# Four changes of order in a fused attention and spiking-FFN kernel: first weight pieces, the wait ahead of the products, two norms and the row maxima

## The diff under test

Four edits. GpSimd issues the loads of the first four pieces of the transposed weight right behind its last cast, ahead of the first pair's sums, and no longer one by one behind those of pairs 1 to 4. The first half of a pair's products waits for the first two of GpSimd's three operations, and the second half, which alone reads the third's result, has a wait of its own for it. Where a block's boundary (`p == 0`) falls on the first of a token block's two norms, VectorE does both norms ahead of the seven sums; before, the second came a pair later and so behind them. The row maxima of both softmaxes are taken one pair earlier, which for the query side is ahead of a boundary's sums (`SQ - 1` is 96, a multiple of 16).

```diff
@@ -586,10 +586,10 @@
                 po.wait_ge(sem["wcast"], DST_FREE[k])
                 po.tensor_copy(pr_dst(16 + k), STG2[i]).then_inc(sem["wcast"], 1)
+            for i in range(4):
+                load_piece(WqkT_d, 0, i)
             for n in range(NP):
                 combos(n)
-                if 1 <= n < 5:
-                    load_piece(WqkT_d, 0, n - 1)
                 if n in (6, 7):
                     load_piece(WqkT_d, 0, 2 * n - 8)
                     load_piece(WqkT_d, 0, 2 * n - 7)
@@ -722,7 +722,7 @@
             def products_a(n):
                 b, p = 2 + n // 16, n % 16
-                pe.wait_ge(sem["cmb"], 3 * n + 3)
+                pe.wait_ge(sem["cmb"], 3 * n + 2)
                 if b == 2:
                     pe.wait_ge(sem["fold"], 4 * (p + 1))
                 h, g = hr(n), gr(n)
@@ -734,6 +734,7 @@
             def products_b(n):
                 p = n % 16
                 h, g = hr(n), gr(n)
+                pe.wait_ge(sem["cmb"], 3 * n + 3)
                 product(n, 3, h[:, 0:128], wblk(p, 1))
                 product(n, 4, h[:, 384:512], wblk(p, 2))
                 product(n, 7, g[:, 512:640], wblk(p, 6))
@@ -1453,8 +1454,9 @@
                 for key in sides(n):
                     side_out(key)
-                if n in NORM_AT:
-                    ln_norm(NORM_AT[n])
+                for k in (n, n + 1) if p == 0 else () if p == 1 else (n,):
+                    if k in NORM_AT:
+                        ln_norm(NORM_AT[k])
                 if b > 2 and p == 0:
                     for i in range(7):
                         acc_add(b - 1, i)
@@ -1468,9 +1470,9 @@
                 if n < 3:
                     fold(13 + n)
-                if n == SQ - 1:
+                if n == SQ - 2:
                     soft_rowmax("q")
-                if n == SK - 1:
+                if n == SK - 2:
                     soft_rowmax("k")
```

## The program it belongs to

```python
xn = _layernorm(x, axis=-1)                      # x: (8, 4096, 1024)
s = attention(xn, Wq, bq, Wqa, bqa, Wk, bk, Wka, bka, Wt, bt)
g = _silu(ffn(xn, W_fc, W_proj))
x = x + s * g

# attention (additive pooling, 16 heads of 64)
mixed_q = hidden_states @ Wq + bq
mixed_k = hidden_states @ Wk + bk
q_w = jax.nn.softmax((mixed_q @ Wqa + bqa) * scale, axis=1)
pooled_q = jnp.einsum('bsh,bshd->bhd', q_w, mixed_q.reshape(b, s, h, dh)).reshape(b, 1, dm)
mixed_qk = mixed_k * pooled_q
k_w = jax.nn.softmax((mixed_qk @ Wka + bka) * scale, axis=1)
pooled_k = jnp.einsum('bsh,bshd->bhd', k_w, mixed_qk.reshape(b, s, h, dh))
wv = pooled_k[:, None, :, :] * mixed_q.reshape(b, s, h, dh)
return wv.reshape(b, s, dm) @ Wt + bt + mixed_q

# ffn: squared ReLU between two projections, then five steps of a spiking neuron
h = jnp.square(jax.nn.relu(jnp.einsum('bsd,fd->bsf', x, W_fc)))
y = jnp.einsum('bsf,df->bsd', h, W_proj)
# mem = 0.9 * mem + y - reset; the output is the share of steps with mem > 1
```

## Baseline

| | |
|---|---|
| median of 3 runs | 1108.71 us (1108.64 to 1109.95) |
| profiled execution, its own time | 1111.99 us |
| span of its slowest core (core 0) | 1110.4 us |
| spans of the other cores | 1101.9 to 1106.5 us |
| mean granted TensorE clock | 0.993 (core 0) to 0.998 |
| TensorE matmul busy | 1072.7 us, 97% |
| GpSimd busy | 586.9 us, 53% |
| VectorE busy | 517.7 us, 47% |
| ScalarE busy | 417.9 us, 38% |
| share of TensorE in the chain that ended last | 84% |

### Profiler output for the unedited kernel

One profiled execution on the slowest core, in us unless ns is written; L12 is line 12 of the kernel. 1 busy time (PEld: TensorE's weight loads), 2 busy tenths in 40 slices (PEclk: granted clock), 3 DMA queues, 4 the chain that ended last, 5 costly groups with the idle time before them and its releaser, 6 DMA issues.

```text
span 1110.4 us, 25211 instructions; the slowest of 8 cores (1101.9 to 1110.4 us)
## 1 busy us (share of the span) xinstructions
PE 1072.7 (97%) x8852; PEld 763.3 (69%) x9000; DVE 517.7 (47%) x785; ACT 417.9 (38%) x748; POOL 586.9 (53%) x780
## 2 busy tenths in 40 slices
PE   6999999999999999999999999999999999999997
PEld 4444476777777777777877777778777777644443
DVE  4464455554635462414242322323244424449998
ACT  2340042445454545434343433343434343352221
POOL 3555367564756564656667754747575758200000
PEclk8999999999999999999999999999999999999999
DMA  8999824142323232221524534424441119929994
GB/s 279 323 339 310 272 45 86 64 137 95 124 84 138 87 134 101 80 84 39 173 88 84 77 139 138 138 64 155 104 99 44 62 30 239 310 92 300 327 348 163
DMA packets 59742, 166.46 MB, mean 150 GB/s; under 512 B 6882, under 2 KB 15202, under 8 KB 59106
## 3 DMA queue, kind: packets, MB, share of 16 engines
q1 hardware_dynamic: 39744, 116.93, 33.0%
q10 hardware_dynamic: 14114, 37.41, 9.0%
q0 software_dynamic: 5760, 10.49, 6.1%
HBM read 137.54 MB, written 37.75 MB: 158 GB/s over the span
## 4 chain that ended last, share of the span: by engine, by line
PE 84%; DVE 6%; issue 5%; DMA 2%; POOL 1%; ACT 1%; DVEq 0%; SPq 0%; ACTq 0%; POOLq 0%
PE PS L691 32%; PE PS L716 16%; PE PS L705 15%; PE PS L917 6%; PE PS L663 5%; PE PS L650 4%; PE PS L885 2%; DVE RT L1395 1%; PE PS L810 1%; DVE SMF L1184 1%; PE PS L801 1%; PE PS L749 1%; DMA XTP<-WqkT 1%; PE PS L641 1%; DMA X<-x 1%
## 5 line engine op out<-in xcount | busy, mean ns | idle before, releaser
L691 PE MATMUL PS<-XNF,AB 128*128 128x256 bf16 x3584 | 428.3, 273 | 0.7
L691 PEld LDWEIGHTS PS<-XNF,AB 128*128 128x128 bf16 x3584 | 351.0, 98 | 89.2 <-issue 1.7
L570 POOL TENSOR_TENSOR RS<-RS 128x256 bf16<-128x256 bf16 x224 | 213.0, 951 | 302.2 <-ACT RS L1034 301.3
L1026 ACT ACTIVATE RT<-PS 128x512 f32<-128x512 f32 x224 | 134.0, 598 | 415.4 <-PE PS L691 407.8
L705 PE MATMUL PS<-AB,RS 128*128 128x256 bf16 x1568 | 245.0, 273 | 3.3 <-POOL RS L572 2.2
L716 PE MATMUL PS<-AB,RS 128*128 128x512 bf16 x765 | 238.7, 380 | 6.1
L705 PEld LDWEIGHTS PS<-AB,RS 128*128 128x128 bf16 x1568 | 143.8, 97 | 39.8 <-issue 5.9
L572 POOL TENSOR_TENSOR RS<-RS 128x256 bf16<-128x256 bf16 x224 | 170.8, 762 | 0.0
L1273 DVE SCALAR_TENSOR_TENSOR CNT<-YS,CNT 128x1024 bf16<-128x1024 f32 x120 | 163.5, 1363 | 5.6
L1034 ACT ACTIVATE RS<-RT 128x512 bf16<-128x512 f32 x224 | 141.1, 630 | 20.5
L571 POOL TENSOR_TENSOR RS<-RS 128x128 bf16<-128x128 bf16 x224 | 133.0, 594 | 0.0
(11 more groups left out here) (150 smaller groups left out, 809.1 us busy)
## 6 DMA issues: line engine op xcount, KB each, us to landing
AB<-Wfc SPq DMA_DIRECT2D x32, 512.0 KB, 12.0
AB<-x SPq DMA_DIRECT2D x32, 512.0 KB, 12.7
out<-AB ACTq DMA_DIRECT2D x31, 512.0 KB, 7.4
X<-x SPq DMA_DIRECT2D x28, 512.0 KB, 3.9
AB<-Wproj SPq DMA_DIRECT2D x26, 512.0 KB, 11.2
XTP<-xtm_scratch SPq DMA_DIRECT2D x44, 256.0 KB, 3.3
XTP<-xn_scratch SPq DMA_DIRECT2D x18, 512.0 KB, 3.3
AB<-xn_scratch SPq DMA_DIRECT2D x16, 512.0 KB, 15.4
```

The lines of the kernel that those rows point to most:

```text
L570: po.tensor_tensor(g[:, 128:384], h[:, 0:256], h[:, 256:512], ALU.add).then_inc(sem["cmb"], 1)
L691: ins = pe.matmul(hbk(("h", n))[:, half * 256:(half + 1) * 256], fc_cols(2 * (n % 16) + half, c), xnf(b)[:, c * 256:(c + 1) * 256], start= ...
L1026: ac.activation(RB, hbk(("h", n)), AF.Relu).then_inc(sem["ha"], 1)
```

## Measured

Run time went down by 0.76%.

The changed kernel takes 1100.83 us (median), the kernel before 1109.84 us beside it on the same chip. The ratio of their times is 0.9924, with a 95% interval of 0.9907 to 0.9941: 8.4 us less (6.5 to 10.3 us). The two medians are over all seven runs of each kernel, some of them slow at a lower granted clock on some cores, and the ratio compares the fast runs alone. The profiled execution took 1099.63 us; its cores span 1094.6 to 1098.1 us, against 1101.9 to 1110.4 us before.

A forecast was written before the change was run, and what follows sets the result against it. TensorE was taken as the bound, each removed wait saving its own length: 2.6 (norms) + 1.2 (maxima) + 1.9 (third operation) + 0.6 (pair 0) = 6.3 us. From 1108.7 us that gives 1102.4 us, range 1099.8 to 1106.2.

The forecast's parts named there:

- GpSimd's third operation: Products in three places wait 2.2 us for an operation the first half doesn't read; some 1.9 us go.
- Norms and maxima: Transposes' two waits of 1.3 us for a norm go, 2.6 us; the transposed maxima's wait of 1.2 us goes too.
- The wait at pair 0: The 0.8 us put down to the fold is the same wait for GpSimd's third operation; some 0.6 us go.
- a wait to be worth its idle time: On TensorE, a wait that goes shortens the run by its own length, the next pairs being limited by matmuls.
- Loads: Four loads put ahead of pair 0 give nothing; the 2.2 us belong to last pieces, whose loads stay.
- The new wait in each pair: Mid-pair wait holds back weight prefetch 0.04 us in 224 pairs: 9 us added, about 1111.4 us; slower 0.06.

## Looking back

### Why the prediction was right, and which term was too small

**The outcome and its main cause.** The forecast was 1102.4 us, from a sum of 6.3 us; the kernel got 8.4 us faster (6.5 to 10.3). The cause is that waits of TensorE went away on a path where TensorE is the bound. Read as the time from one pair's ReLU to the next, 7.85 us are gone, all at the pairs where TensorE had waited for a norm, for the row maxima or for GpSimd's third operation: 2.95, 1.25 and 3.65 us. With the four loads alone the kernel took as long as before (ratio 1.000, 0.999 to 1.001), and with the loads put back in the changed kernel it still gained 7.8 us, so the gain is that of the other three parts. The rest up to 8.4 us lies inside the interval.

**Norms and maxima: right, a little small.** The prediction took 2.6 us for two transposes that wait for a norm done behind the seven sums at a block's boundary, and 1.2 us for a wait for the row maxima. The pairs got shorter by 1.47, 1.48 and 1.25 us. The sums weren't delayed, as forecast: they still started when their products ended.

**GpSimd's third operation: the term that was mis-sized.** TensorE's products waited for the last of the three operations with which GpSimd adds and subtracts quarters of the hidden values. The prediction took 1.9 us off three such waits of 2.2 us in all, reasoning that an operation of 0.71 us covers hardly more than each wait. The same places gave 2.58 us, and two waits that the list doesn't show (the pairs from ReLU 199 to 201) another 0.51 us: 3.1 us in place of 1.9. Two things were missed. The operation takes 1.65 us, not 0.71, in the very pairs that waited, so it was long enough to account for the whole of each wait. With the wait split, the first half's products and the transposes behind them run while it goes on, and between ReLU 37 and 38 all of it is hidden but 0.14 us: the second half starts 0.36 us behind the transposes (274.58 to 274.94), where an undisturbed stream has 0.22 us. And idle time is not the loss, as the next point has it. The wait at pair 0, which the profile puts down to the fold, a VectorE operation on the second weight, was taken to be GpSimd's too, and it was: 0.6 us forecast, 0.56 us measured with all parts, 0.55 us with the split wait alone.

**Idle time understates a wait.** The prediction took a wait to be worth its idle time. The profile's list of waits counts from the modelled end of the last matmul, but in a stream the next one starts before that end: the transpose follows the start of two plain products by 0.43 us when it needn't wait, though they are shown as 0.59 us long. So a wait of 1.31 us cost 1.48 us, one of 0.83 us 0.98, one of 0.37 us 0.53, and one of 0.13 us, not listed at all, 0.29 us: about 0.16 us more each. The excess isn't the same everywhere: the wait of 1.17 us for the maxima cost 1.24 us, since there the next operation starts 0.52 us behind the products even when it needn't wait. The Trainium skill, page "TensorE: Matmul & The Clock Gate", section "Step-by-step: what each phase is for", says that the drain of one matmul overlaps the fill of the next; the trace agrees, 0.59 us long against 0.43 us apart, and what the waits for norms and for GpSimd cost beyond their idle time is that overlap.

**Loads: right.** The prediction said that the loads put ahead give nothing, since TensorE waits for the last pieces, whose loads stay. That wait is still there, 2.2 us on the slowest core. Its price was not part of the forecast, and it is not fixed: 2.2 us of idle cost 4.1 us on the slowest core before, where the granted clock fell to 0.50 behind it, and 2.3 us on the slowest core after, where it didn't.

**The new wait in each pair: right.** The strongest slower case was that a second wait, between the halves of each pair's products, holds TensorE back by 0.04 us in each of 224 pairs. With the wait split in two as the only change, a plain pair stays at 3.37 us. It costs 0.11 to 0.14 us only where TensorE has just been idle, and in the changed kernel those idle stretches are gone.

**Not seen: the parts need each other.** The prediction added the parts as if each stood alone. With only VectorE's order changed the kernel gained 3.0 us (0.8 to 5.2), by pairs 3.13 us, where the three waits were worth 4.19 us: in the pairs behind two of them 0.53 us each came back as waits for GpSimd's third operation, reached earlier. With only the wait split it gained 3.8 us, by pairs 3.27 us, of which 0.38 us were lost behind the waits for norms and maxima that were still there. Together they give 7.85 us by pairs, 1.45 us more than the two apart, since each takes away what the other runs into: 1.06 and 0.38 us.

### What to carry to other kernels

Where one engine is the bound, a list of its waits is a good first sum of what a reordering can give, but read what a wait costs from start to start against an undisturbed stretch, not from the idle figure, and look for waits too short for the list. For a wait that you mean to shift, take the duration of the awaited operation in the very pair that waited, not a typical one. Before you add up parts, ask what the engine meets next once a wait is gone: half a microsecond of one part was given back until another part took away the next wait.

### What the runs showed of the hardware

How long an elementwise operation of GpSimd on 128 x 256 bf16 (L572) takes depends on what VectorE does beside it, and on which of the two starts first. With only VectorE's order changed, one from 384.30 took 1.65 us beside a `scalar_tensor_tensor` of VectorE with both inputs in SBUF (a spiking step, 384.16 to 385.42). On core 0 of the kernel before, all 15 that start during such a step take 1.64 to 1.73 us, and the 156 with no VectorE operation beside them 0.66 to 0.67 us. Where GpSimd started 0.22 us first, on that core, it took 0.66 us and VectorE's step took longer, 1.52 us:

```profile
152.93 0.66 POOL L572 TENSOR_TENSOR RS<-RS 128x256 bf16<-128x256 bf16 x1
153.15 1.52 DVE L1273 SCALAR_TENSOR_TENSOR CNT<-X,CNT 128x1024 uint8<-128x1024 f32 x1 [0.47 <-DVE CNT L1273]
```

The same kind of step took 1.23 us from 273.72 (core 5, before), 0.03 us ahead of GpSimd's operation, which then took 1.72 us. The Trainium skill, page "SBUF — State Buffer", section "Who interferes with whom", says that a VectorE instruction with two SBUF inputs contends with a GpSimd instruction that reads SBUF, and names issue order as what decides who waits; both agree with these rows.

A semaphore wait that is already met cost TensorE nothing in a full stream (3.37 us a pair with one wait or two) and 0.11 to 0.14 us right behind an idle stretch of 1.2 to 1.3 us, at three places and with the wait split alone.
